# Attention slots of a two-layer transformer kernel taken in pairs, and another order of the stacked rows

## What was changed

It takes the slots two by two (attend_two): scores and transposed scores, the weighted sums if they are due, scores and transposed scores again, and only then dense work; the lists of VectorE and ScalarE are laid out anew to match. The split parts of q and k are kept in another order (high q, low k, low q, high k), so that two of the three pieces copied into the stack read adjacent parts. In the opening, job 2 is projected between the scores of job 0, the scores of job 0 alternate between the two pairs of banks (so do the transposed scores of the last job), the low parts of two weights are made on VectorE, and the second block's weights are loaded part by part later. The second block's output bias is added into mid before it is stored (x_rowed) and not when it is read, and the broadcast row and the output have two buffers.

```diff
-LONG_BANKS = {"mB": 2, "V": 0, "d0": 1, "d1": 2, "o0": 0, "o1": 1, "G0": 2, "G1": 0, "oT": 1, "q0": 0, "U0": 2, "mA": 2, "out": 1,
-              "U1": 0, "G2": 2, "G3": 1, "U2": 0, "U3": 1, "TB": 2, "q1": 0, "TA": 2}
-SHORT_BANKS = {"mB": 2, "q0": 2, "o0": 0, "o1": 1, "q1": 2, "mA": 1, "oT": 0, "V": 1, "TA": 2, "out": 0}
-MADE_AFTER = {"mA": 0, "mB": 1, "o0": 2, "o1": 2, "oT": 2, "out": 2, "q0": -1, "q1": -1, "TA": -2}
+OPENING_BANKS = {"mB": 2, "V": 0, "o0": 0, "o1": 1, "oT": 1, "q0": 0, "mA": 2, "out": 1, "TB": 2, "q1": 0, "TA": 2}
+LONG_BANKS = {"d0": 0, "mB": 1, "V": 2, "d1": 0, "o0": 1, "o1": 2, "q0": 0, "G0": 1, "G1": 2, "oT": 0, "U0": 1, "G2": 2, "mA": 0,
+              "G3": 1, "out": 0, "U1": 2, "U2": 1, "U3": 0, "TB": 2, "q1": 1, "TA": 2}
+SHORT_BANKS = {"mB": 0, "q0": 2, "o0": 0, "o1": 1, "q1": 2, "mA": 0, "oT": 1, "V": 2, "TA": 0, "out": 1}
+MADE_AFTER = {"mA": 0, "mB": 1, "o0": 2, "o1": 2, "oT": 2, "out": 2, "TB": 2, "q0": -1, "q1": -1, "TA": -2}
...
-            js = (slice(1, 3), slice(1, 4, 2), slice(0, 3, 2))[piece]
+            js = (slice(0, 4, 3), slice(0, 2), slice(2, 4))[piece]
...
-                wait(pe, n.maxed, j, SLOTS, sl)
+                banks = s_bank
+                if j == 0 and sl % 2 == 1:
+                    banks = t_bank
+                    if sl > 1:
+                        pe.wait_ge(n.maxed, sl - 1)
+                elif j == 0:
+                    if sl > 0:
+                        pe.wait_ge(n.maxed, sl - 1)
+                else:
+                    wait(pe, n.maxed, j, SLOTS, sl)
                 for q in range(TT):
                     for par in range(2):
                         p0 = 64 * par
-                        last = mm(s_bank[par][:, q * S:(q + 1) * S], stack[p0:p0 + ROWS, r, sl, 0, q * P:(q + 1) * P],
+                        last = mm(banks[par][:, q * S:(q + 1) * S], stack[p0:p0 + ROWS, r, sl, 0, q * P:(q + 1) * P],
                                   stack[p0:p0 + ROWS, r, sl, 1, :], start=True, stop=True)
                 last.then_inc(n.s_made, 1)
...
-                wait(pe, n.exped, j, SLOTS, sl)
+                banks = t_bank
+                if j == JOBS - 1 and sl % 2 == 1:
+                    banks = s_bank
+                if j == JOBS - 1 and sl > 0:
+                    wait(pe, n.maxed, j, SLOTS, SLOTS)
+                    wait(pe, n.exped, j, SLOTS, sl - 1)
+                else:
+                    wait(pe, n.exped, j, SLOTS, sl)
                 for k in range(TT):
...
+                if sl == 4:
+                    project_qk(2, 0)
+                if sl == 6:
+                    project_qk(2, 1)
+                if sl == 7:
+                    project_v(2)
+                    turnA(3)
             pe.wait_ge(ones_in, 16 * 2 * STACKS)
...
-                wait(dve, n.res_rowed, j, 1, 1)
+                if on(j, 0):
+                    wait(dve, n.res_rowed, j, 1, 1)
+                else:
+                    wait(dve, n.res_loaded, j, 16, 16)
...
-                V.tensor_tensor(qk_hl[:, t, 0:4:3, :], qk[:, t, :, :], qk_hl[:, t, 1:3, :].bitcast(F32),
-                                ALU.subtract).then_inc(n.qk_low, 2)
+                for q in range(2):
+                    V.tensor_tensor(qk_hl[:, t, 2 - q, :], qk[:, t, q, :], qk_hl[:, t, 3 * q, :].bitcast(F32),
+                                    ALU.subtract).then_inc(n.qk_low, 1)
...
+            def attend_two(i, sl):
+
+                attend(i, sl)
+                weigh(i, sl)
+                attend(i, sl + 1)
+
             def long_step(i):
+                attend_two(i, 0)
+                if on(i - 4, 0):
+                    ffn_out(i - 4, 0, 1)
+                max_turn(i - 1, 1)
+                project_v(i)
+                if on(i - 4, 0):
+                    ffn_out(i - 4, 1, 0)
+                    ffn_out(i - 4, 1, 1)
+                o_turn(i - 2)
+                attend_two(i, 2)
+                project_qk(i + 1, 0)
+                if on(i - 3, 0):
+                    gate(i - 3, 0)
+                    gate(i - 3, 1)
+                turn_attn(i - 2)
+                if on(i - 3, 0):
+                    up(i - 3, 0)
+                attend_two(i, 4)
+                if on(i - 3, 0):
+                    gate(i - 3, 2)
+                max_turn(i, 0)
+                if on(i - 3, 0):
+                    gate(i - 3, 3)
+                project_out(i - 2)
+                if on(i - 3, 0):
+                    up(i - 3, 1)
+                attend_two(i, 6)
+                if on(i - 3, 0):
+                    up(i - 3, 2)
+                    up(i - 3, 3)
+                if on(i - 2, 0):
+                    turnB(i - 2)
+                project_qk(i + 1, 1)
+                if on(i - 3, 0):
+                    ffn_out(i - 3, 0, 0)
+                turnA(i + 2)
...
             def short_step(i):
+                attend_two(i, 0)
+                if i == SHORT:
+                    ffn_out(i - 4, 0, 1)
+                    project_v(i)
+                if on(i - 1):
+                    max_turn(i - 1, 1)
+                if i == SHORT:
+                    ffn_out(i - 4, 1, 0)
+                    ffn_out(i - 4, 1, 1)
+                if on(i + 1):
+                    project_qk(i + 1, 0)
+                attend_two(i, 2)
+                if on(i - 2):
+                    o_turn(i - 2)
+                if on(i + 1):
+                    project_qk(i + 1, 1)
+                attend_two(i, 4)
+                if on(i):
+                    max_turn(i, 0)
+                if on(i - 2):
+                    turn_attn(i - 2)
+                if on(i + 1):
+                    project_v(i + 1)
+                attend_two(i, 6)
+                if on(i + 2):
+                    turnA(i + 2)
+                if on(i - 2):
+                    project_out(i - 2)
...
             def long_step(i):
+                maxima(i, 0)
+                maxima(i, 1)
+                if on(i - 3, 0):
+                    norm_splitB(i - 3)
+                if on(i - 4, 0):
+                    add_ffn(i - 4, 0)
+                if on(i, 0) and i > SHARED:
+                    times_cos(i, 1)
+                norm_lowA(i + 1)
+                if on(i, 0) and i > SHARED:
+                    qk_lower(i, 1)
+                if i == B - 1:
+                    low_w1(0)
+                if i == B + 2:
+                    low_w1(2)
+                if on(i - 4, 0):
+                    add_ffn(i - 4, 1)
+                maxima(i, 2)
+                norm_o(i - 2)
...
+                exps(i - 1, 0)
+                if i > SHARED:
+                    affineA(i + 1)
+                take_o(i - 2, 3)
+                exps(i - 1, 1)
+                take_m(i - 1, 1)
+                take_v(i)
+                norm_highA(i + 1)
+                if on(i, 0) and i > SHARED:
+                    qk_higher(i, 1)
+                if i == B - 1:
+                    high_w1(0)
...
-                G.tensor_tensor(x_res[:, :, :], x_res[:, :, :],
-                                row[:, j // B, :].unsqueeze(1).broadcast_to([P, TT, D]),
+                G.tensor_tensor(x_res[:, :, :], x_res[:, :, :], row[:, 0, :].unsqueeze(1).broadcast_to([P, TT, D]),
                                 ALU.add).then_inc(n.res_rowed, 1)
+
+            def add_next_row(j):
+
+                wait(pool, n.ffn_added, j, 2, 2)
+                wait(pool, n.stored, j - 1, 16, 16)
+                G.tensor_tensor(x_rowed[:, :, :], x_ffn[:, :, :], row[:, 1, :].unsqueeze(1).broadcast_to([P, TT, D]),
+                                ALU.add).then_inc(n.mid_rowed, 1)
...
                 if on(j, 0):
-                    wait(sp, n.ffn_added, j, 2, 2)
-                    sp.dma_start(tokens(mid, j), x_ffn[:, :, :]).then_inc(n.stored, 16)
+                    wait(sp, n.mid_rowed, j, 1, 1)
+                    sp.dma_start(tokens(mid, j), x_rowed[:, :, :]).then_inc(n.stored, 16)
                 else:
                     wait(sp, n.finished, j - B, 1, 1)
-                    sp.dma_start(tokens(out, j - B), x_out).then_inc(n.stored, 16)
...
+            def load_w1(c):
+                sp.dma_start(part_of(w1, c),
+                             w_all[4].rearrange("p (k n) -> p k n", k=KT)[:, :, PARTS[c]]).then_inc(w1_in[c], 16)
```

More of the change, by code:

```diff
@@ L306, in bias_row @@
                 for k in range(KT):
-                    mm(o, bvb[layer][:, k, :], weights[:, k * 1024 + 768:(k + 1) * 1024], start=k == 0, stop=False)
+                    mm(o, bvb[layer][:, k, :], weights[k], start=k == 0, stop=False)
                 mm(o, ones[0:1, 0:P], bo_row[0:1, layer, :], start=False, stop=True).then_inc(row_made, 1)
@@ L334, in scores_t @@
                         p0 = 64 * par
-                        last = mm(t_bank[par][:, k * S:(k + 1) * S], stack[p0:p0 + ROWS + 1, r, sl, 1, k * P:(k + 1) * P],
+                        last = mm(banks[par][:, k * S:(k + 1) * S], stack[p0:p0 + ROWS + 1, r, sl, 1, k * P:(k + 1) * P],
```

(127 more changed lines are left out.)

677 lines of the change are left out of this document (274 added, 403 removed).

## What the kernel has to compute

```python
nx = _ada_rmsnorm(x, time_emb, w_norm1, t1_w1, t1_b1, t1_w2, t1_b2)
q, k, v = heads(nx @ wq + bq), heads(nx @ wk + bk), heads(nx @ wv + bv)
q = q * c + _rotate_half(q) * si
k = k * c + _rotate_half(k) * si
probs = softmax(einsum('bshd,bthd->bhst', q, k) / sqrt(HEAD_DIM))
x = x + einsum('bhst,bthd->bshd', probs, v).reshape(b, s, D_MODEL) @ wo + bo
nx = _ada_rmsnorm(x, time_emb, w_norm2, t2_w1, t2_b1, t2_w2, t2_b2)
x = x + gelu(nx @ w_gate) * (nx @ w_up) @ w_down
# second block, hidden = x
h = _sln(hidden, w, ln_g, ln_b, Wg, bg, Wb, bb)
q, k, v = split(h @ Wqkv.T + bqkv)
att = softmax(einsum('bhqd,bhkd->bhqk', q, k)) / D ** 0.5
h1 = einsum('bhqk,bhkd->bhqd', att, v) @ Wp.T + bp + hidden
out = _sln(h1, w, ln_g, ln_b, Wg, bg, Wb, bb) + h1
```

## Where the time went without the edit

| | before |
|---|---|
| time, median of 3 | 1882.67 us |
| profiled execution, its own time | 1881.16 us |
| span of the trace | 1879.4 us |
| TensorE (PE) busy | 1797.0 us, 96% |
| VectorE (DVE) busy | 1406.2 us, 75% |
| ScalarE (ACT) busy | 1323.8 us, 70% |
| GpSimd (POOL) busy | 458.6 us, 24% |
| PE busy in 0 to 60, 60 to 120 us | 38.18, 42.22 us |
| PE busy in 600 to 900 us (first block) | 298.40 us |
| PE busy in 1820 to 1850, 1850 to 1880 us | 22.52, 8.63 us |
| granted clock in 0 to 60, 60 to 120, 600 to 900 us | 0.76, 0.76, 1.00 |

### Profiler output for the unedited kernel

How to read it: one execution, slowest core, us unless ns; L and a number is a source line. 1 busy time by engine, 2 the same in 40 slices (tenths; PEclk the granted TensorE clock), 3 DMA queues, 4 the chain that set the end, 5 groups by cost and what they waited for, 6 DMA issues and landing times. The chain is left out here.

```text
span 1879.4 us, 45159 instructions
## 1 busy us (share of the span) xinstructions
PE 1797.0 (96%) x17232; PEld 1464.0 (78%) x17232; DVE 1406.2 (75%) x2450; ACT 1323.8 (70%) x2128; POOL 458.6 (24%) x392
## 2 busy tenths in 40 slices
PE   7689999999999999999999999999999999999994
PEld 6468888888888888888888888888777777777763
DVE  5667777777777777777777767666888888888884
ACT  3457777767777776777677677766777778877773
POOL 1412222222222222222222222000222222222223
PEclk8689999999999999999999999999999999999997
DMA  6644454444445344534444454345777777777761
GB/s 184 131 83 83 88 91 80 85 94 89 85 83 99 79 89 89 91 84 85 92 85 91 86 91 88 72 80 86 138 146 139 147 146 145 151 136 152 134 129 51
DMA packets 148885, 196.31 MB, mean 104 GB/s; under 512 B 21505, under 2 KB 89633, under 8 KB 148162
## 3 DMA queue, kind: packets, MB, share of 16 engines
q1 hardware_dynamic: 146466, 191.08, 52.9%
q10 hardware_dynamic: 2208, 2.36, 0.8%
HBM read 49.60 MB, written 25.23 MB: 40 GB/s over the span
## 5 line engine op out<-in xcount | busy, mean ns | idle before, releaser
L689 DVE TENSOR_REDUCE mx<-s_pair 128x4 f32<-128x1024 f32 x512 | 625.4, 1222 | 216.6 <-PE s_pair L321 211.4
L1114 ACT ACTIVATE probs<-t_pair 128x1024 f32<-128x1024 f32 x512 | 524.9, 1025 | 260.6 <-PE t_pair L335 254.1
L276 PE MATMUL d_banks<-nbh,wh 128*128 128x256 f32 x1024 | 299.3, 292 | 0.7 <-DVE qk_hl L818 0.7
L321 PE MATMUL s_pair<-stack 48*128 48x256 f32 x2048 | 262.6, 336 | 30.0 <-DVE mx L689 22.3
L277 PE MATMUL d_banks<-nbh,wl 128*128 128x256 f32 x1024 | 288.3, 281 | 0.0
L278 PE MATMUL d_banks<-nbl,wh 128*128 128x256 f32 x1024 | 287.3, 281 | 0.0
L346 PE MATMUL o_bank<-probs,val 128*17 128x256 f32 x4096 | 274.9, 387 | 0.0
L321 PEld LDWEIGHTS s_pair<-stack 48*128 48x128 f32 x2048 | 156.0, 189 | 111.7 <-DVE mx L689 35.8
L276 PEld LDWEIGHTS d_banks<-nbh,wh 128*128 128x128 f32 x1024 | 192.9, 188 | 32.9 <-issue 28.7
L335 PE MATMUL t_pair<-stack 49*128 49x256 f32 x2048 | 206.7, 280 | 6.2 <-ACT probs L1114 5.9
L277 PEld LDWEIGHTS d_banks<-nbh,wl 128*128 128x128 f32 x1024 | 193.0, 188 | 0.0
(11 more groups left out here) (127 smaller groups left out, 3743.2 us busy)
## 6 DMA issues: line engine op xcount, KB each, us to landing
stack<-qk_hl SPq DMA_DIRECT2D x750, 128.0 KB, 4.7
qk_sw<-qk SPq DMA_DIRECT2D x256, 64.0 KB, 2.0
x_in<-in_x SPq DMA_DIRECT2D x32, 256.0 KB, 3.3
x_res<-in_x SPq DMA_DIRECT2D x32, 256.0 KB, 2.6
mid<-x_ffn SPq DMA_DIRECT2D x32, 256.0 KB, 4.9
mid_n<-x_nrm SPq DMA_DIRECT2D x32, 256.0 KB, 3.2
x_in<-mid_n SPq DMA_DIRECT2D x32, 256.0 KB, 6.1
x_res<-mid SPq DMA_DIRECT2D x32, 256.0 KB, 5.3
```

The costliest lines, as they stand in the source:

```text
L276: mm(o, ah, bh, start=start and k == 0, stop=False, skip_group_check=True)
L321: last = mm(s_bank[par][:, q * S:(q + 1) * S], stack[p0:p0 + ROWS, r, sl, 0, q * P:(q + 1) * P], stack[p0:p0 + ROWS, r, sl, 1, :], start=T ...
L689: V.tensor_reduce(mx[:, half, :, s::HALF].rearrange("p q c -> p c q"), s_pair[:, :, :].rearrange("p c (q k) -> p c q k", q=TT), AX_X, ALU. ...
L1114: A(probs[:, g % 2, :, h:h + 2, :].rearrange("p k j q -> p j k q"), t_pair[:, :, :].rearrange("p c (k q) -> p c k q", k=TT), ACT.Exp, scal ...
```

## Expected

TensorE was taken to set the pace in the steady stretches, with slack in the opening and ending. The terms 5 - 14 - 9 = -18 us gave 1864 us, range 1836 to 1892, with a 0.60 chance of faster.

## Measured

New time over old: 1.0105, so slower.

The changed kernel takes 1905.25 us (median, 1903.53 to 1909.32), the kernel before 1884.88 us in the runs beside it: a ratio of 1.0105, 95% interval 1.0075 to 1.0136. It is slower by about 1%, which is clear of the interval though small, and above the range that was given (1836 to 1892). The profiled execution has a span of 1902.7 us, 23.3 us more than before.

A forecast was written before the change was run, and what follows sets the result against it.

The forecast's parts named there:

- the steady stretches: Double slots in the iterations: -27 to +16 us over four times 67 iterations, taken as +5 us.
- the opening: Before 120 us: job 2 projected between job 0's scores, two bank pairs and fewer weights loaded give back about 14 us.
- the ending: Last 60 us: alternated banks, second buffers and the row addition off the chain give back 9 us.
- TensorE sets the pace: Steady stretches: TensorE is busy 315.55 of 320 us in the second layer, so only its stream and waits count.
- Half the changes between attention and dense work go: Double slots: one pair of changes, about 0.20 us extra, drops in every two slots, four in an iteration.
- Two scores with nothing dense between them are at least 1.82 us apart: Double slots: second scores need the first maximum, adding 0.1 to 0.16 us, up to 0.1 more at the second exponential.
- The net of both: Dropped changes against added waiting: -0.10 to +0.06 us per double slot; +5 us taken for VectorE or ScalarE sometimes late.
- The strongest way to the other side: Late VectorE and ScalarE cost 0.3 us per double slot: about 1920 us everywhere, 1895 second layer only; chance of slower 0.22.
- The longer pieces of the stack are off the path: Stack copies: the longer pieces, like the removed row addition, are off the path; no term in the sum.

## Looking back

### Why the prediction was wrong: a maximum behind a transfer

The forecast was 1864 us, 18 us faster; it became 20 us slower than the kernel before. The main cause is the order in the lists of VectorE and ScalarE in the iterations of the first block, which had been laid out anew for the double slots. Two operations of the next job's rope chain (the rotary positions: bias on ScalarE, swap of halves by transfer, cosines on VectorE, sines and the sum on GpSimd, then the split) stood ahead of work that TensorE waits for: VectorE's multiplication by the cosines (which waited 2.70 us for a transfer) ahead of a maximum, and ScalarE's high parts of q and k ahead of an exponential and of a copy that frees a bank. With these two put behind, and nothing else changed, the kernel takes 1878.5 us instead of 1905.3. With two more bank waits removed in the same way it takes 1873.4 us, the same as with single slots put back in these iterations (1874.1 us).

By terms, in the profiled executions: the steady stretches were forecast at +5 us and measured +35.5; the opening at -14, measured +0.7; the ending at -9, measured -12.9. Together -18 against +23.3 us.

Point by point:

- **TensorE sets the pace, so that only its stream and its waits count: right.** Its busy time between 600 and 900 us went from 298.40 to 288.66 us, and an iteration of the first block from 36.70 to 37.82 us. These iterations make up 34 us of the loss, in a span that grew by 23.
- **Half the changes between attention and dense work go, 0.20 us each, 0.80 us an iteration: right in the amount.** Measured in the starts of the matmuls, changes and turns (the small products that transpose a tile) fell by 0.77 us an iteration. It is not made up as forecast: the steps into the scores went from eight to four (0.09 us extra each), but the first dense product after attention, with its 0.10 us extra, comes four times an iteration before and after; the rest lies in the steps around the turns. The Trainium skill says, in TensorEngine Tiling (Array Packing), Key Properties, that changing the tiling mode drains TensorE; the extra 0.09 us on the way into the scores and 0.10 us on the way out fit that, and no run here shows that the drain is what they are.
- **Two scores with nothing dense between them are at least 1.82 us apart: right.** They are 1.82 to 1.90 us apart wherever VectorE is free. With the two operations moved, so that no late maximum is left, the four weighted sums and the way to the next work take 0.81 us an iteration more than before, 0.20 us a double slot, which cancels the 0.77 us above. With the first maximum halved the distance fell to 1.66 us, and an iteration of the second block from 18.67 to 18.18 us.
- **The net of both, with VectorE or ScalarE sometimes late, taken as +5 us: the step that failed, mis-sized.** The stretch measured +34 us in the first block and +1 us in the second. An iteration of the first block became 1.12 us longer: 0.81 for scores that follow closer than their maximum allows, less 0.77 for the changes, and then 0.54 for one late maximum, 0.49 for waits for banks among the dense products, and 0.05 elsewhere. The lateness, which the forecast took for something occasional, is thus nearly all of it. It came in every iteration at the same place, the third double slot (2.44 us between the scores, where the other three have 1.83 to 1.90), and from what stood ahead in the list, not from load: VectorE had been idle for 2.70 us before the operation that made it late. The diff showed it: the cosines moved from behind the maximum of slot 4 to ahead of it. It was not asked what that operation itself waits for, nor how much room the new order leaves: before, it also waited in 7 of 16 iterations (up to 2.05 us) and nothing was lost, as the next scores were 3.7 us or more away.
- **The strongest way to the other side was the right mechanism, put in the wrong block.** The prediction named late maxima as the way to a loss, 0.3 us in each double slot, and priced them by the load of the second block, where VectorE is busiest (277 of 320 us): about 1920 us everywhere, about 1895 us in the second block alone. (Its own terms give 1940 for the first: 268 double slots times 0.3 us are 80 us; 1882.7 and 80, less the 23 us of the opening and the ending.) But there every double slot took 1.82 to 1.90 us and an iteration was a steady 18.67 us (mean before 18.6, with a scatter of 18.3 to 19.2 that has gone). The loss was in the first block, where VectorE was busy 230 of 300 us, and in one double slot of four.
- **The opening gives back 14 us: wrong.** The scores of job 3 start at 121.2 us, before at 120.5. The work of job 2 was indeed moved in between the scores of job 0, but the maxima of those scores then stood behind the same kind of wait: for a transfer, and for ScalarE's high parts. With one of 0.5 us, the waits for these maxima cost TensorE 11.0 us, where eight shorter ones cost it 11.9 us before. PE's timeline, and VectorE's, of the changed kernel:

```profile
47.71 0.80 PE L345 MATMUL t_pair<-stack 48*128 48x256 f32 x4 [3.99 <-DVE mx L719]
55.02 0.38 PE L297 MATMUL d_banks<-ident,mx 128*16 128x128 f32 x1 [6.51 <-DVE mx L719]
```

```profile
45.83 0.69 DVE L837 TENSOR_TENSOR qk<-qk,rope 128x512 f32<-128x512 f32 x1 [2.67 <-DMA qk_sw<-qk]
46.44 1.22 DVE L719 TENSOR_REDUCE mx<-t_pair 128x4 f32<-128x1024 f32 x1
49.68 1.83 DVE L843 TENSOR_TENSOR qk_hl<-qk,qk_hl 128x256 fp32r<-128x256 f32 x2 [2.02 <-ACT qk_hl L1220]
51.43 0.67 DVE L1105 COPY x_mids<-o_bank 32x512 f32<-32x512 f32 x1
...
53.76 1.21 DVE L719 TENSOR_REDUCE mx<-t_pair 128x4 f32<-128x1024 f32 x1
```

  The scores of job 0 start 3.8 us sooner (41.3 us), but take 23.4 us instead of 19.5, and the next two iterations together take 56.5 us instead of 55.9. That the opening would gain without these waits was not tried.
- **The ending gives back 9 us: right, a little more.** From the scores of job 63 to the end it takes 47.3 us instead of 60.2, 12.9 us less. Which of the alternated banks, the second buffers and the moved row addition gave how much was not separated. The granted clock in that stretch is 0.91 where it was 0.79, so a part of the gain may be the clock's. With single slots in the first block, and this ending, the kernel is faster than the one before by a ratio of 0.994 (0.9923 to 0.9957).
- **The longer pieces of the stack are off the path: right.** The packets fell in number (148,885 to 133,446 in all) and the landing of the stack from 4.7 to 4.3 us, and with single slots put back an iteration of the first block takes 36.70 us, as before. In the second block they, or the other changes there, may be what took away the scatter; that stays open.

Why one fix alone did nothing is the other half of the explanation. With only the cosines put behind the maximum, the scores came 0.54 us closer and the time did not fall (1908.3 us): ScalarE's list was held by the same chain one step on, and the output projection took over the wait, 0.69 us an iteration. With both engines off the chain the gain showed. ScalarE's move alone was not tried, so how much of the 27 us it gives by itself is open. The Trainium skill (Trainium Architecture — The Big Picture, Inside one NeuronCore) says that each engine runs its own instruction stream and that they synchronize only through semaphores; the trace agrees: the late chain reached TensorE through the lists of VectorE and ScalarE, where the work that it needed stood behind the operation that waited.

### What to carry to other kernels

When a change moves an operation within an engine's list, ask what that operation itself waits for, above all a transfer, and what the critical engine needs from the operations behind it; how busy the engine is said little here. Ask too how much room the new order leaves: the same wait was free with scores 3.7 us or more apart and cost TensorE 0.54 us an iteration where they are to be 1.83 us apart. A late chain that enters several lists has to be taken off all of them, and one fix without effect does not clear it. A copy of 0.25 us that frees a bank can be the most expensive place in a list: put behind two gelus and their table load, it made TensorE wait 3.10 us an iteration instead of 0.69, was followed by 3 us and more at the lower clock (1.2 GHz) each time, and cost 100 us in all.

### What the runs showed of the hardware that was not expected

**A wait of 3 us cost TensorE another 1.4 us.** With the copy of the turned maxima behind two gelus, TensorE idled 2.8 us (720.9 to 723.7 us of that trace), restarted at 0.12 us from one dense product to the next, and about 1 us later fell to 0.21 us, with a granted clock of 0.50 (1.2 GHz) from 724.7 to 727.9 us, while it was busy all the time. It came in every iteration from job 8 to job 23: such a stretch began 0.3 to 1.2 us after the restart, held 14 to 22 products and added 1.3 to 2.1 us, about 1.4 us on average. In the run where that wait was 0.69 us the granted clock between 600 and 900 us is 1.00.

**VectorE beside GpSimd.** Some of VectorE's operations in SBUF got longer where GpSimd worked at the same time. The scaling of the input (two instructions of 128 x 256) took 1.65 us here, where the kernel before has a mean of 347 ns for each. In all eight iterations between 600 and 900 us one of the two ran beside GpSimd's addition and took 1.39 us:

```profile
720.32 1.65 DVE L766 TENSOR_SCALAR x_in<-x_in,rstda 128x256 f32<-128x256 f32 x2
```

```profile
720.48 1.34 POOL L1489 TENSOR_TENSOR x_res<-x_res,row 128x512 f32<-128x512 f32 x1 [4.30 <-DVE hid_l L873]
```

It is not new with the change: in the kernel before, 24 of the 64 subtractions that make the low parts of the first norm (128 x 512) took up to 1.76 us instead of 0.68, beside GpSimd. Between 600 and 900 us VectorE was busy for 229.94 us, before for 220.09. The Trainium skill (GPSIMD Engine Reference, Specifications) lists the SBUF interfaces as shared with VectorE for instructions with two SBUF inputs or in a two-port mode; the trace agrees, in that the scaling is long where the addition runs beside it; which of the two conditions the scaling falls under no run here shows. This lengthening was not the cause of the loss: with only the two operations moved off the rope chain VectorE was busy for 234.85 us of the same stretch, more than in any other run, and the kernel was 27 us faster.
